# Halves for queries and keys, tiled last output, new load layout and new engine orders in a fused two-layer cross-attention kernel

### What does this kernel compute?

```python
# layer 0, for x (64, 64, 256) and ctx (64, 64, 256)
z = layernorm(x, ln1)                                   # stage A: self-attention
q, k, v = split(z @ w_qkv + b_qkv)
x = x + attention(q, k, v, maskA) @ w_ao + b_ao         # scores * mask - 10000 * (1 - mask), softmax
z = layernorm(x, ln2)                                   # stage B: cross-attention to ctx
q = z @ w_q + b_q; k, v = split(ctx @ w_kv + b_kv)
x = x + attention(q, k, v, maskB) @ w_co + b_co
x = x + gelu(layernorm(x, ln3) @ w1 + b1) @ w2 + b2     # stage M: MLP
# layer 1                                               # stage C: cross-attention, gated
a = layernorm(ctx, ln)
q, k, v = x @ Wq.T, a @ Wk.T, a @ Wv.T
out = x + tanh(gate) * (attention(q, k, v, maskC) @ Wo.T)
```

### What was edited?

Every projection to queries or keys in stages A, B and C, one step into one bank before, becomes two steps (Q0, Q1, K0, K1) of 128 features, each with a bank and a ready semaphore of its own; the scores wait for all four. The last output is turned, projected, added and stored per token tile (oT0, oT1, AO0, AO1), in four stores instead of two. Weights, tokens, context and stage B's mask lie in DRAM as they will in SBUF, one row per partition; stage A's mask and the gate become part of the constants, the row biases are loaded later, and the loads have another order. VectorE takes a share of the steps that ScalarE or GpSimd had (queries, keys, values, offset additions) and GpSimd others (the context's low parts); the small bias products shrink from eight instructions to two. The semaphores of a piece's steps become one counter. The orders of the engines, the banks' homes and the dummy matmuls' places are all new; the number of dummy matmuls goes from 35 to 20. In the cleared value buffers' order, A's second unit is cleared third instead of first.

```diff
     "pe": """
-        A.zT.0 A.Q.0 A.K.0 A.V.0 A.zT.1 A.S1.0 A.S0.0 A.Q.1 A.K.1 A.V.1 A.T3.0 A.S0.1 A.S1.1 A.T1.0 A.T0.0 A.T2.0
-        A.O1.0 A.O0.0 A.T0.1 A.oT.0 A.T1.1 A.T3.1 A.AO.0 A.T2.1 A.O0.1 A.O1.1 B.K.1 A.oT.1 B.K.0 B.zT.0 B.V.0 A.AO.1
-        B.Q.0 B.V.1 C.cT.0 C.cT.1 B.S0.0 B.S1.0 B.zT.1 B.Q.1 B.T0.0 B.T1.0 B.S0.1 B.S1.1 B.O0.0 B.T2.0 B.T3.0 B.O1.0
-        B.T0.1 B.oT.0 B.T2.1 B.AO.0 B.T1.1 B.T3.1 B.O0.1 B.O1.1 C.V.0 B.oT.1 M.zT.0 C.K.0 C.K.1 B.AO.1 M.H1.0 M.H0.0
-        M.H3.0 M.Y0.0 M.zT.1 M.Y1.0 M.H2.0 M.H3.1 M.H1.1 M.H0.1 M.Y2.0 M.Y0.1 M.Y3.0 M.Y1.1 C.xT.0 M.H2.1 C.Q.0
-        M.Y2.1 C.S0.0 M.Y3.1 C.V.1 C.S1.0 C.xT.1 C.T0.0 C.Q.1 C.T1.0 C.S1.1 C.T2.0 C.S0.1 C.T3.0 C.O0.0 C.O1.0
-        C.T2.1 C.T3.1 C.T1.1 C.O1.1 C.T0.1 C.oT.0 C.O0.1 C.AO.0 C.oT.1 C.AO.1
+        A.zT.0 A.Q1.0 A.Q0.0 A.K1.0 A.K0.0 A.zT.1 A.V.0 A.S0.0 A.K0.1 A.Q0.1 A.Q1.1 A.K1.1 A.S1.0 A.V.1 B.K0.0
+        B.K0.1 B.V.0 A.S0.1 A.T0.0 A.S1.1 A.T1.0 B.K1.0 A.T3.0 B.K1.1 B.V.1 A.O0.0 A.T0.1 A.T2.0 A.T2.1 A.O1.0
+        A.oT.0 A.T1.1 A.AO.0 A.T3.1 A.O0.1 A.O1.1 C.cT.0 A.oT.1 B.zT.0 A.AO.1 B.Q0.0 C.K0.0 C.cT.1 B.Q1.0 C.V.0
+        B.S1.0 B.zT.1 B.S0.0 C.K1.1 B.Q0.1 C.V.1 B.Q1.1 B.T2.0 C.K0.1 C.K1.0 B.T3.0 B.S1.1 B.T0.0 B.O1.0 B.T1.0
+        B.S0.1 B.O0.0 B.T3.1 B.oT.0 B.T2.1 B.AO.0 B.T1.1 B.T0.1 B.O1.1 B.O0.1 B.oT.1 M.zT.0 B.AO.1 M.H1.0 M.H0.0
+        M.H2.0 M.zT.1 M.Y0.0 M.H3.0 M.Y1.0 M.H0.1 M.H2.1 M.Y0.1 M.H1.1 M.Y2.0 M.Y1.1 M.Y3.0 M.Y2.1 C.xT.0 M.H3.1
+        C.Q1.0 C.Q0.0 M.Y3.1 C.S0.0 C.xT.1 C.S1.0 C.Q0.1 C.Q1.1 C.T0.0 C.S1.1 C.S0.1 C.T2.0 C.T1.0 C.T3.0 C.O0.0
+        C.T3.1 C.T2.1 C.O1.0 C.T0.1 C.oT0.0 C.O1.1 C.T1.1 C.AO0.0 C.oT1.1 C.O0.1 C.oT1.0 C.AO1.1 C.oT0.1 C.AO1.0
+        C.AO0.1
...
     "dve": """
-        A.ln.0 small.0 A.norm.0 A.ln.1 A.off.0 A.norm.1 A.K.0 A.mask3.0 A.mask2.0 A.mask0.0 A.mask1.0 A.max3.0
-        A.max2.0 A.sub3.0 A.max1.0 W.B_kv.0 A.max0.0 A.sub0.0 A.mask0.1 A.mask1.1 A.mask3.1 A.mask2.1 A.max0.1
...
+        A.ln.0 small.0 A.off.0 A.norm.0 A.ln.1 A.norm.1 A.Q0.0 A.K1.0 A.K0.0 A.zT.1 A.V.0 A.mask0.0 C.off.0
+        A.mask1.0 A.off1.0 A.max0.0 B.off.1 A.mask2.0 A.mask3.0 A.off3.0 A.max2.0 A.max3.0 C.ln.1 A.max1.0 A.sub1.0
...
     "pool": """
-        zero.A.1 zero.A.0 zero.B.0 zero.B.1 A.rstd.0 A.rstd.1 A.res.1 A.res.0 A.off3.0 A.off2.0 A.off1.0 A.off0.0
-        A.sub2.0 A.sub1.0 W.B_kv.0 A.off0.1 A.off1.1 A.off2.1 A.off3.1 A.sub1.1 W.M_1.0 A.sub2.1 W.C_k.0 B.res.0
-        B.rstd.0 W.C_v.0 C.rstd.1 C.rstd.0 B.res.1 B.rstd.1 B.off0.0 B.off1.0 B.off3.0 B.off2.0 B.sub3.0 B.off1.1
-        B.off0.1 B.off2.1 B.off3.1 B.sub3.1 M.res.0 M.rstd.0 M.res.1 M.rstd.1 C.sub2.0 C.sub3.0 C.sub2.1 C.sub3.1
+        zero.A.0 zero.B.1 zero.A.1 zero.B.0 A.rstd.0 A.rstd.1 B.cTlo.0 W.B_kv1.0 B.cTlo.1 A.res.0 A.res.1 A.off0.0
+        W.B_kv0.0 A.sub0.0 A.off2.0 W.C_k0.0 A.sub2.0 C.rstd.1 A.sub3.0 A.off0.1 A.off2.1 A.sub0.1 A.sub2.1 W.M_11.0
+        A.off3.1 C.rstd.0 A.sub3.1 B.res.0 B.rstd.0 C.cTlo.0 B.res.1 B.rstd.1 C.cTlo.1 B.off2.0 B.off3.0 B.off0.0
+        B.sub3.0 B.sub0.0 B.sub1.0 B.off3.1 B.off2.1 B.sub3.1 B.sub2.1 B.off0.1 B.sub1.1 M.res.0 M.rstd.0 M.res.1
+        M.rstd.1 M.zTlo.1 C.sub0.0 C.sub1.0 C.sub2.0 C.sub3.0 C.sub3.1 C.sub2.1 C.sub0.1
     """,
...
-WARM = {("A.zT", 0): 12, ("A.Q", 0): 3, ("A.O1", 0): 2, ("B.Q", 1): 4, ("B.T1", 0): 3,
-        ("B.O1", 0): 3, ("B.T2", 1): 3, ("C.S1", 1): 3, ("C.AO", 1): 2}
+WARM = {("A.zT", 0): 12, ("A.Q1", 0): 3, ("A.oT", 0): 3, ("B.oT", 1): 2}
+PARTED = ["M.zT"]
+PARTED_WEIGHTS = ["B_kv", "C_k", "C_v", "M_1"]
+STORES = "0.0 1.1 1.0 0.1"
...
-SPLIT = {"B_kv": (("dve", 0, 1), ("pool", 1, 2)), "C_k": (("pool", 0, 2),), "C_v": (("pool", 0, 2),),
-         "M_1": (("dve", 0, 1), ("pool", 1, 2))}
+SPLIT = {n: [(0, WCOLS[n][1])] if WCOLS[n][0] * WCOLS[n][1] <= 2 * H else
+            [(0, WCOLS[n][1] // 2), (WCOLS[n][1] // 2, WCOLS[n][1])] for n in PARTED_WEIGHTS}
...
-            def rest(dst, src):
-                sp.dma_start(dst, src).then_inc(rest_in, 16)
-            def weights(name):
-                sp.dma_start(raw[name], d["w_" + name].rearrange("(k p) c -> p k c", p=P)).then_inc(w_in[name], 16)
+            def weights(*names):
+                for n in names:
+                    sp.dma_start(raw[n].rearrange("p k c -> p (k c)"), d["w_" + n]).then_inc(w_in[n], 16)
...
-                sp.dma_start(x_of["A"][u][:, :, :], x_d[u]).then_inc(x_in[u], 16)
-            def context_in(u):
-                sp.dma_start(zc[u][:, :, :], c_d[u]).then_inc(ctxc_in[u], 16)
+                sp.dma_start(x_of["A"][u][:, :, :].rearrange("p t c -> p (t c)"), x_d[u]).then_inc(x_in[u], 16)
+            def ctx_features_in(u):
+                sp.dma_start(ctx_b[u][:, :, :].rearrange("p k t -> p (k t)"), cT_d[u]).then_inc(ctxb_in[u], 16)
...
+            def context_in(u):
+                sp.dma_start(zc[u][:, :, :].rearrange("p t c -> p (t c)"), c_d[u]).then_inc(ctxc_in[u], 16)
             tokens_in(0)
             sp.dma_start(consts[:, :], d["constants"]).then_inc(const_in, 16)
-            weights("A_q")
-            weights("A_k")
+            weights("A_q", "A_k")
+            tokens_in(1)
             weights("A_v")
-            tokens_in(1)
-            for hp in range(2):
-                mask = d["mask_1x1xSxS2_fc1"].rearrange("o q s k -> (o s) q k")
-                rest(maskA[hp * S:(hp + 1) * S, :, :], mask.broadcast_to([S, TILE, S]))
-            rest(gate[:, :], d["L1_xattn_gate"].rearrange("(o c) -> o c", o=1).broadcast_to([P, 1]))
-            rest(brow[:, :, :].rearrange("p v c -> p (v c)"), d["rows"].broadcast_to([P, 3 * H]))
-            sp.dma_start(ctx_b[0][:, :, :], cT_d[0]).then_inc(ctxb_in[0], 16)
+            ctx_features_in(0)
             weights("B_kv")
-            sp.dma_start(ctx_b[1][:, :, :], cT_d[1]).then_inc(ctxb_in[1], 16)
+            ctx_features_in(1)
             weights("A_o")
+            sp.dma_start(brow[:, :, :].rearrange("p v c -> p (v c)"), d["rows"].broadcast_to([P, 3 * H])).then_inc(rows_in, 16)
+            masks_in(0)
             context_in(0)
-            weights("B_q")
-            weights("C_k")
-            weights("C_v")
-            weights("B_o")
+            weights("B_q", "C_k", "C_v")
+            masks_in(1)
             context_in(1)
-            weights("M_1")
-            weights("M_2")
-            weights("C_q")
-            weights("C_o")
-            for u in range(U):
-                sp.wait_ge(tokens[u], 4)
-                sp.dma_start(y_d[u], x_out["C"][u][:, :, :]).then_inc(stored, 16)
-            sp.wait_ge(stored, 16 * U)
+            weights("B_o", "M_1", "M_2", "C_q", "C_o")
+            for piece in STORES.split():
+                t, u = map(int, piece.split("."))
+                sp.wait_ge(final[u][t], 1)
+                sp.dma_start(y_d[u][:, t, :], x_out["C"][u][:, t, :]).then_inc(stored, 16)
+            sp.wait_ge(stored, 16 * U * T)
...
             def feature_major(name, u):
-                src, w, col = FEATURE[name]
+                src, w, col, rows_of = FEATURE[name]
                 parts = operand_parts(src, w, u)
                 b = claim(name, u)
-                for m in range(2):
+                for m in range(rows_of):
                     n = 0
                     for xp, wp in parts:
...
+            def queries(a, m, u):
+                b = wait_full(act, f"{a}.Q{m}", u)
+                act.wait_ge(small_done, 3)
+                q_all = b[:, 0:TOK].rearrange("p (b q) -> p b q", b=UB)
                 for e in range(2):
                     if a == "C":
-                        last = nc.scalar.activation(q2[u][:, :, :, e, :], q_all, ACT.Copy, scale=qscale[:, e:e + 1])
+                        last = nc.scalar.activation(q2[u][:, m, :, e, :], q_all, ACT.Copy, scale=qscale[:, e:e + 1])
                     else:
-                        for m in range(KC):
-                            last = nc.scalar.activation(q2[u][:, m, :, e, :], q_all[:, m], ACT.Identity,
...
+            def last_tokens(t, u):
+                b = wait_full(dve, f"C.AO{t}", u)
+                nc.vector.tensor_tensor(x_out["C"][u][:, t, :], b[:, 0:H], x_of["C"][u][:, t, :], ALU.add).then_inc(final[u][t], 1)
...
             def small():
                 dve.wait_ge(const_in, 16)
                 nc.vector.tensor_scalar(qscale[:, :], parity[:, 0:2], HD ** -0.5, None, ALU.mult).then_inc(small_done, 1)
                 dve.wait_ge(small_done, 1)
-                for n, a in enumerate("AB"):
-                    for e in range(2):
-                        nc.vector.tensor_scalar(qbias[:, n, e, :], bias[:, BQ[a]:BQ[a] + KC], qscale[:, e:e + 1], None, ALU.mult)
-                        last = nc.vector.tensor_scalar(kbias[:, n, e, :], bias[:, BK[a]:BK[a] + KC],
-                                                       parity[:, 2 + e:3 + e], None, ALU.mult)
-                last.then_inc(small_done, 1)
-                dve.wait_ge(small_done, 2)
+                both = [P, 2, 2, KC]
```

(166 more changed lines are left out.)

415 lines of the change are left out of this document (242 added, 173 removed).

### Where does the old version spend its time?

How to read it: one execution, slowest core, us unless ns; L and a number is a source line. 1 busy time by engine, 2 the same in 40 slices (tenths; PEclk the granted TensorE clock), 3 DMA queues, 4 the chain that set the end, 5 groups by cost and what they waited for, 6 DMA issues and landing times.

```text
span 142.0 us, 2941 instructions; the slowest of 8 cores (140.4 to 142.0 us)
## 1 busy us (share of the span) xinstructions
PE 126.5 (89%) x1155; PEld 105.6 (74%) x1155; DVE 89.6 (63%) x186; ACT 66.4 (47%) x124; POOL 62.6 (44%) x71
## 2 busy tenths in 40 slices
PE   6839969998669999998988999999999999999990
PEld 2226758886449998867757999999989897697760
DVE  0822869988899999798999954230020099199411
ACT  4011595977613575935343196424404508534310
POOL 7822709999997549396952404100000001350000
PEclk9986999889996899999999999999999999999999
DMA  3768994795000000000000000000000000000022
GB/s 103 200 173 226 303 249 135 245 354 177 12 0 5 0 7 0 0 0 5 0 0 0 5 0 5 0 0 0 5 0 0 0 2 5 0 0 5 0 74 74
DMA packets 8589, 8.40 MB, mean 59 GB/s; under 512 B 2176, under 2 KB 7936, under 8 KB 8576
## 3 DMA queue, kind: packets, MB, share of 16 engines
q1 hardware_dynamic: 8576, 8.22, 19.1%
HBM read 7.69 MB, written 0.52 MB: 58 GB/s over the span
## 4 chain that ended last, share of the span: by engine, by line
PE 44%; POOL 17%; DVE 13%; issue 12%; DMA 6%; SPq 3%; ACT 3%; POOLq 0%
PE banks L383 13%; POOL prob L853 11%; PE banks L412 10%; PE banks L398 7%; DMA brow<-in_rows 6%; PE banks L450 4%; PE banks L437 3%; PE banks L427 3%; POOL prob L859 3%; DVE ctx_lo L658 3%; POOL x_and_bias L842 2%; PE banks L461 2%; DVE stats L741 1%; DVE rmax L696 1%; PE banks L357 1%
## 5 line engine op out<-in xcount | busy, mean ns | idle before, releaser
L859 POOL TENSOR_TENSOR prob<-prob,rmax 128x512 f32<-128x512 f32 x10 | 11.6, 1175 | 35.9 <-DVE rmax L696 35.9
L583 ACT ACTIVATE prob<-banks 128x512 f32<-128x512 f32 x24 | 13.7, 597 | 18.0 <-PE banks L437 18.0
L696 DVE TENSOR_REDUCE rmax<-prob 128x8 f32<-128x512 f32 x24 | 16.1, 679 | 2.5 <-POOL prob L853 2.4
L437 PE MATMUL banks<-consts,prob 128*128 128x128 f32 x96 | 14.5, 284 | 2.6 <-POOL prob L859 2.2
L437 PEld LDWEIGHTS banks<-consts,prob 128*128 128x128 f32 x96 | 10.6, 142 | 5.8 <-POOL prob L859 2.8
L412 PE MATMUL banks<-w_M,prob 128*128 128x256 f32 x64 | 14.7, 381 | 0.0
L469 PE MATMUL banks<-blank 128*128 128x512 bf16 x35 | 12.0, 482 | 1.4 <-POOL half L814 1.4
L412 PEld LDWEIGHTS banks<-w_M,prob 128*128 128x128 f32 x64 | 11.9, 190 | 1.6
L853 POOL TENSOR_TENSOR prob<-prob,maskB_off 128x512 f32<-128x512 f32 x8 | 11.3, 1440 | 3.6 <-DVE prob L687 3.6
L853 POOL TENSOR_TENSOR prob<-prob,maskA_off 128x512 f32<-128x512 f32 x8 | 10.8, 1383 | 4.1 <-DVE prob L687 4.1
L687 DVE TENSOR_TENSOR prob<-banks,maskC_off 128x512 f32<-128x512 f32 x8 | 5.2, 684 | 11.0 <-PE banks L427 11.0
(11 more groups left out here) (127 smaller groups left out, 281.5 us busy)
## 6 DMA issues: line engine op xcount, KB each, us to landing
w_M<-in_w_M SPq DMA_DIRECT2D x2, 1024.0 KB, 13.2
tok_even<-in_x SPq DMA_DIRECT2D x2, 256.0 KB, 5.3
ctx_feat<-in_ctx_features SPq DMA_DIRECT2D x2, 256.0 KB, 10.9
w_B_kv<-in_w_B_kv SPq DMA_DIRECT2D x1, 512.0 KB, 11.8
z_ctx<-in_ctx SPq DMA_DIRECT2D x2, 256.0 KB, 7.6
out<-tok_even SPq DMA_DIRECT2D x2, 256.0 KB, 2.2
brow<-in_rows SPq DMA_DIRECT2D x1, 384.0 KB, 9.1
w_A_q<-in_w_A_q SPq DMA_DIRECT2D x1, 256.0 KB, 5.4
```

The costliest lines, as they stand in the source:

```text
L437: last = nc.tensor.transpose(b[:, n * P:(n + 1) * P], prob[u][:, r, n, :], ident[:, :])
L583: nc.scalar.activation(prob[u][:, r, :, :].rearrange("p n k -> p (n k)"), b, ACT.Exp).then_inc(exped[u][r], 1)
L696: nc.vector.tensor_reduce(rmax[u][:, r, :], by_row(u, r), AX.X, ALU.max).then_inc(maxed[u][r], 1)
L859: nc.gpsimd.tensor_tensor(p3, p3, rmax[u][:, r, :].unsqueeze(2).broadcast_to([P, BL * TILE, S]), ALU.subtract).then_inc(shifted[u][r], 1)
```

### How fast was the old version?

| what | value |
|---|---|
| time before, median of 3 (lowest to highest) | 144.39 us (144.02 to 144.47) |
| profiled execution, its own time | 143.85 us |
| its span on the slowest core | 142.0 us (cores 140.4 to 142.0) |
| TensorE matmul / weight load busy | 126.5 us (89%) / 105.6 us (74%) |
| VectorE / ScalarE / GpSimd busy | 89.6 / 66.4 / 62.6 us |
| chain that ended last, by engine | TensorE 44%, GpSimd 17%, VectorE 13%, DMA 6%, ScalarE 3% |
| DMA packets | 8589, 8.40 MB; 7936 of them under 2 KB |

### Faster or slower?

The edit saved 4.6% of the run time.

The changed kernel takes 138.16 us (median) against 144.37, a ratio of 0.9544 with a 95% interval of 0.9501 to 0.9586: 6.2 us less. In some executions cores of one die lag (one of the changed kernel's four took 653 us, the others 137.55 to 138.30): these are left out of all ratios here, and where a variant's profiled execution is one of them, only the cores of the other die are read.

A forecast was written before the change was run, and what follows sets the result against it. It took an early cross-engine wait, then GpSimd in stage A, TensorE from 72 us and a serial end as bounds; terms of 2.5, 2.5, 1.3 and 1.3 us sum to 7.6, 6.9 kept: 137.5 us, range 132.0 to 142.5.

The forecast's parts named there:

- The wait for the loads: Early stage A: VectorE's mask offsets, waiting for small loads, no longer delay unit 1's normalisation; first scores 2.5 us earlier.
- Filling stage A's holes with stage B's keys and values: Stage A: these projections fill TensorE's idle 1.2 us (32 to 36) and 1.3 us (40 to 46), gaining 2.5 us.
- Fewer dummies: 15 dummy matmuls dropped, eight of them after 68 us at 0.27 us each; some covered waits, so 1.3 us gained.
- The end: Serial end of the kernel: the last projection and its addition halve, gaining 1.0 and 0.3 us.
- The way to slower: Stage A: GpSimd takes more work and fewer dummies keep the clock low; ends some 2 us later, 146.5 us; slower 0.13.

### Why the time came out as forecast, though none of its four terms did

The forecast was 137.5 us, in a range of 132.0 to 142.5; measured were 138.16. Direction, size and range held, but the sum of 7.6 us (6.9 were kept) was made of other parts than the real one: two of its terms were worth nothing, one less than half, one twice its size, and a gain that it did not have made up for them. That the total came out so near is luck.

**The main cause.** TensorE's list now holds real products where it waited or ran dummies, in stage B above all, and the end is shorter. In the kernel before, TensorE did 9.9 us of real work from 58 to 72 us; in the changed one 14.0. With stage C's keys and values put back behind stage B, the ratio to before goes from 0.954 to 0.983 and the span from 135.7 to 140.4 us, and waits of 1.3, 1.5 and 1.1 us return; about 1.5 of these 4.7 us are a lower granted clock (0.88 instead of 1.00 from 58 to 72 us). With the last output made whole again the ratio goes to 0.979, and the stretch behind the last product with the values from 5.8 to 8.8 us. With both undone the one execution that counts took 144.55 us against 144.34, which is the whole gain, though without an interval; cores at like clock say the same, 140.4 to 140.8 us of span against 140.7 and 140.9 in the kernel before and 134.4 to 135.0 in the changed one.

**The wait for the loads: forecast 2.5 us, measured 0.4 to 0.5 us at the first scores, and nothing in the time.** The mask offsets did stand ahead of unit 1's normalisation until 14.82 us, and the change does take that wait away (11.38 us). But the first scores need unit 0's queries and keys, and TensorE is itself busy with those until 17 us on the profiled core, then with the values and unit 1's turn, which its list has ahead of the scores, until 19.07; the granted clock from 9 to 20 us was 0.71 to 0.86 by core. With the new loads alone the kernel before ran at a ratio of 0.9987 (0.9933 to 1.0042). The step that failed: VectorE's wait was taken for the scores' wait; what ends last ahead of the scores was not asked. The Trainium skill (Perfetto Trace Analysis, "DMA Optimizations") says that larger transfers raise throughput where the kernel is bound by DMA; with the new loads alone packets under 2 KB fell from 7936 to 1584, and the time did not move. The trace is in line with that condition: DMA held 6% of the chain that ended last in the kernel before.

**Filling stage A's holes with stage B's keys and values: forecast 2.5 us, about 1.1 by the traces (0.7 by the medians of all cores).** TensorE is full from 20 to 40 us (20.0 us busy, 17.9 before), but its granted clock there is 0.91, and the last projection of stage A ends at 53.6 us, not earlier than the 52.9 of before; 1.8 us of later work is done by then. The step that failed: the two holes were counted in full. From 20 to 40 us they are gone, but from 40 to 58 us TensorE is idle for 2.1 us, 1.3 before, and runs dummies for 0.8. The larger part, 2.3 us in stage B, where C's products now stand, was not in the forecast at all: it missed the same move one stage on.

**Fewer dummies: forecast 1.3 us, measured none.** With 18 dummies left out of the kernel before, TensorE's busy time from 58 to 72 us fell from 12.6 to 10.7 us and its idle time rose by the same; the spans read were 142.3 to 142.7 us, where the same cores had 141.1 to 142.4 at like clock with all dummies in (and the new loads, which did not change the time). The step that failed: some of the dummies' own time was counted as gain. Here they stood in waits, and taking them out gave nothing. The count was off too: eleven dummies stood after 68 us and two still do, so nine went, not eight.

**The end: forecast 1.3 us, measured 2.7.** The mechanism was right and the size was not. Half a projection (1.0) and half an addition (0.3) were counted; TensorE's own share of the stretch fell by 1.15 us and the addition's by 0.27. Not counted: with tiles, one tile's projection runs while the other's turned output is read, so that read and the wait behind it, 0.75 us of the chain before, are covered too; and the last store carries half as much, so the span ends 2.1 us behind the last addition instead of 2.6. With the last output made whole again the stretch grew to 8.8 us, of which some 0.65 us belong to that variant's order of the readers.

**Halves.** The forecast gave them no price of their own beside the first scores. Making the readers of the queries (and of stage A's keys) wait for both halves takes the ratio to before from 0.954 to 0.978 (0.974 to 0.982), 2.8 us of it in stage B, 0.8 in C and nothing in stage A. ScalarE, which reads one half in 1.02 us, is busy for 43% of that span, so it is no bottleneck, but TensorE waits for it. The Trainium skill (Perfetto Trace Analysis, "Optimizing Scalar/DVE Operations") says that where ScalarE or VectorE is not saturated but causes bubbles on other engines, breaking up instructions may let work finish sooner. The trace agrees for pieces that are read as soon as they are full: when the readers wait for both, TensorE waits 1.5, 1.2 and 1.4 us ahead of the scores, where it waited 0, 0 and 0.65; no run here made the reading instructions themselves larger. The costs of undoing single parts, 3.2 us for C's keys and values at like clock, 3.0 for the last output and 3.6 for the halves, add up to more than 6.2. A wait ahead of B's first scores comes back both without C's products (1.3 us) and without the early halves (1.5), so the two probably cover the same wait; no run undid both.

**The way to slower.** It was that a fuller GpSimd, and a clock that stays low with fewer dummies, end stage A some 2 us later. The first half came true: the last turn of stage A's probabilities runs at 46.5 us, at 41.8 before, and GpSimd is busy 70.5 us instead of 62.6. It cost little, because TensorE had B's projections to do meanwhile; GpSimd's share of the chain fell from 17% to 5%. The second half did not: from 9 to 40 us the cores were granted 0.82 to 0.95 with 20 dummies and 0.82 to 0.91 with 35.

What stays open: the rest (which PSUM bank each step uses, VectorE's share of the offset additions, the cleared buffers' order) nets about nothing by the run with both parts undone, but no run isolates any of it. Open too is whether the waits brought the clock of 0.88 in stage B: with the same waits, three cores of one die kept 1.00 and the fourth did not.

### What carries over to other kernels?

Where an engine runs a fixed list, look for products that depend on nothing recent, here the next stage's keys and values, and put them into the waits that dummies fill: the dummies show where the waits are, and taking them out alone won nothing here. Before pricing a wait that is removed, ask what else must be done before its consumer can start, and what that other thing takes at the clock granted there. Let each half of a result go as soon as it is full when other work lies between the halves, and at the end of a program cut the last output so that one piece's projection covers the other's copy and the last store is small.

### What did the runs show of the hardware that was not expected?

In one execution of the changed kernel the cores were granted different clocks at the start although they had done the same: from 9 to 20 us core 5 ran at 0.86 and core 3 at 0.72, after dummies from 1.4 to 6 us and a wait of 3.1 to 3.3 us on both. The first queries took 2.30 us on the one and 3.75 on the other, and the spans were 132.9 and 135.7 us, a spread of almost half of the change's gain. All of it is there by 40 us: stage A's second product with the values starts at 37.66 us on the one and at 40.51 on the other.
